# Graph attention layer on 8 cores: another order of the opening (weights in one padded transfer, longer zero run, value products ahead of the slots)

### What is the reference?

```python
def ref(x, wq, wv, bv, wt, bt, gamma, beta, bn_mean, bn_var):   # wv = wt = adj
    x_q = einsum('dc,bcn->bnd', wq, x)           # 32 queries, x: (128, 128, 1024) f32
    x_k = einsum('dc,bcn->bdn', wq, x)           # keys = queries, turned
    attn = softmax(einsum('bnd,bdm->bnm', x_q, x_k), axis=-1)      # 1024 x 1024 a map
    attn = attn / (1e-9 + attn.sum(axis=1, keepdims=True))
    x_v = einsum('dc,bcn->bdn', wv, x) + bv[None, :, None]
    x_r = einsum('bdn,bnm->bdm', x_v, attn)
    t = einsum('dc,bcn->bdn', wt, x - x_r) + bt[None, :, None]
    t = (t - bn_mean) * rsqrt(bn_var + 1e-5) * gamma + beta        # per channel
    return x + relu(t)
out = layernorm(x + ref(x, ...), axis=-1)
```

### Which lines change?

Only the opening and the first slots of the second stage are touched; the same products are made, of the same sizes.

- The query weights (96 columns) and the six vectors travel in one transfer, padded to 128 columns (512 bytes a row), instead of two of 384 and 24 bytes a row.
- Products of zeros: 10, 4 and 3 in the three places, instead of 7, 8 and 2. The second place is now behind the turn of the adjacency matrix.
- VectorE: the batch norm's scale is made before the splits of the queries, so that three of these stand back to back; `adj_sT_neg` moves to ScalarE, `adj_scaled` to GpSimd, and the rounding of map 1 (`x_hi`) from ScalarE to GpSimd.
- The two products that fold the weights stand ahead of the first scores instead of behind them.
- The first half of the values of map 0 goes to the two attention banks and no longer to `turn_ps`, so it waits for no split of the queries.
- The other operations of the start slots are placed in other slots; the first quarter and more of the attention of map 1 moves into slots 14 and 15.

```diff
-        WARM = (7, 8, 2)
+        WARM = (10, 4, 3)
+        def values_home(b, half):
+            if (b, half) == (0, 0):
+                return att_ps[:, :, :].rearrange("p g (n w) -> p (g n) w", n=2)
+            return turn_ps[:, :].rearrange("p (n w) -> p n w", n=4)
...
             sp.dma_start(x_sb[:, 0, HALVES[0]], x[0][:, HALVES[0]]).then_inc(first_half_loaded, 16)
-            sp.dma_start(wq_sb[:, :], wq_rep).then_inc(wq_loaded, 16)
+            sp.dma_start(weights_sb[:, :], weights).then_inc(weights_loaded, 16)
             sp.dma_start(x_sb[:, 0, HALVES[1]], x[0][:, HALVES[1]]).then_inc(x_loaded[0], 16)
-            sp.dma_start(vec[:, :], vectors).then_inc(vec_loaded, 16)
...
# GpSimd
+            pool.wait_ge(adj_loaded, 16)
+            pool.wait_ge(bn_chain, 2)
+            pool.tensor_tensor(adj_scaled[:, :], adj_sb[:, :], bn_scale[:, 0:1].broadcast_to([P, C]),
+                               ALU.mult).then_inc(adj_scaled_done, 1)
+            pool.wait_ge(x_loaded[1], 16)
+            pool.wait_ge(x_hi_done, 2)
+            pool.tensor_copy(x_hi[:, 1, :], x_sb[:, 1, :]).then_inc(x_hi_done, 2)
...
# ScalarE
             act.copy(w_hi[:, C:2 * C], att_ps[:, 0, 0:C]).then_inc(w_hi_done, 1)
-            round_x(1)
+            act.activation(adj_sT_neg[:, :], att_ps[:, 0, 0:C], ACT.Copy, scale=-1.0).then_inc(neg_copied, 1)
             act.wait_ge(const_mm, 3)
...
             for t in range(START_SLOTS):
-                if t == 15:
-                    copy_pair(PROJECTED, 0)
                 exponent(t // NB, t % NB)
-                if t == 1:
+                if t == 0:
                     copy_vt(0, 0)
-                if t == 3:
+                if t == 2:
                     copy_vt(0, 1)
...
# VectorE
+            dve.wait_ge(weights_loaded, 16)
+            dve.tensor_scalar(bn_veps[:, :], vec[:, VAR:VAR + 1], EPS_BN, None, ALU.add).then_inc(bn_chain, 1)
             split_first_x(0)
...
+            dve.wait_ge(bn_inv_done, 1)
+            dve.scalar_tensor_tensor(bn_scale[:, :], vec[:, GAMMA:GAMMA + 1], 0.5, bn_inv[:, :],
+                                     ALU.mult, ALU.mult).then_inc(bn_chain, 1)
             split_first_x(1)
...
             split_q(0, 0, 0)
             split_q(0, 1, 0)
-            dve.wait_ge(bn_chain, 4)
-            dve.scalar_tensor_tensor(bn_scale[:, :], vec[:, GAMMA:GAMMA + 1], 0.5, bn_inv[:, :],
-                                     ALU.mult, ALU.mult).then_inc(bn_chain, 1)
-            dve.wait_ge(adj_loaded, 16)
-            dve.wait_ge(bn_chain, 5)
-            dve.tensor_scalar(adj_scaled[:, :], adj_sb[:, :], bn_scale[:, 0:1], None, ALU.mult).then_inc(made_const, 1)
-            dve.tensor_tensor(bn_part[:, :], bn_diff[:, :], bn_scale[:, :], ALU.mult).then_inc(bn_chain, 1)
             split_q(0, 1, 1)
             adj_parts()
+            product_low_part()
             for t in range(START_SLOTS):
                 row_max(t // NB, t % NB)
                 if t == 0:
-                    product_low_part()
                     split_q(0, 0, 1)
...
                 if t == 12:
+                    row_recip(1, 0)
                     combine(0, 0)
+                    combine(0, 1)
...
# TensorE
             keep_warm(WARM[0])
-            project_first()
-            keep_warm(WARM[1])
-            pe.wait_ge(made_const, 4)
+            project_first(0)
+            project_first(1)
+            pe.wait_ge(made_const, 3)
+            pe.wait_ge(adj_scaled_done, 1)
             pe.transpose(att_ps[:, 0, 0:C], adj_scaled[:, :], ident[:, :]).then_inc(const_mm, 1)
+            keep_warm(WARM[1])
+            pe.wait_ge(neg_copied, 1)
+            pe.wait_ge(bv_spread, 1)
+            pe.matmul(att_ps[:, 1, 0:C], adj_sb[:, :], adj_sT_neg[:, :], start=True, stop=True).then_inc(const_mm, 1)
+            pe.matmul(att_ps[:, 1, C:2 * C], bv_cols[:, :], adj_sT_neg[:, :], start=True,
+                      stop=True).then_inc(const_mm, 1)
             keep_warm(WARM[2])
             for t in range(START_SLOTS):
                 scores(t // NB, t % NB)
-                if t == 0:
-                    pe.wait_ge(neg_copied, 1)
-                    pe.matmul(att_ps[:, 1, 0:C], adj_sb[:, :], adj_sT_neg[:, :], start=True, stop=True).then_inc(const_mm, 1)
-                    pe.matmul(att_ps[:, 1, C:2 * C], bv_cols[:, :], adj_sT_neg[:, :], start=True,
-                              stop=True).then_inc(const_mm, 1)
                 if t == 1:
                     values_and_adj(0, 0)
+                if t == 2:
+                    values_and_adj(0, 1)
                 if t == 3:
-                    values_and_adj(0, 1)
+                    attend_first(0)
                 if t == 4:
-                    attend_first(0)
+                    project(1)
                 if t == 5:
-                    project(1)
+                    attend_first(1)
...
                 if t == 12:
                     attend_first(7)
+                    project(2)
                 if t == 13:
-                    project(2)
-                if t == 14:
                     attend_first_rest(0)
                     attend_first_rest(1)
+                if t == 14:
                     attend_first_rest(2)
+                    attend_first_rest(3)
+                    attend(1, 0, slice(0, NB // 2))
                 if t == 15:
-                    attend_first_rest(3)
+                    values_adj_queries(PROJECTED, 0)
+                    attend(1, 0, slice(NB // 2, NB))
+                    attend(1, 1, slice(0, NB // 2))
+                    values_adj_queries(PROJECTED, 1)
```

More of the change, by code:

```diff
@@ L44, with attention_kernel @@
 BV, BT, GAMMA, BETA, MEAN, VAR = range(6)
-def attention_kernel(nc, x, adj, wq_rep, vectors, shuffle, q_shuffle, out):
+QUERIES = 32
+def attention_kernel(nc, x, adj, weights, shuffle, q_shuffle, out):
     B, C, N = x.shape
-    REP = wq_rep.shape[1]
-    D = REP // 3
+    D = QUERIES
+    REP = 3 * D
     NB = N // P
@@ L77, in attention_kernel @@
         adj_sb = sb("adj_sb", [P, C])
-        wq_sb = sb("wq_sb", [P, REP])
-        vec = sb("vec", [P, 6])
+        weights_sb = sb("weights_sb", [P, P])
+        wq_sb = weights_sb[:, 0:REP]
+        vec = weights_sb[:, REP:P]
         zeros = sb("zeros", [P, P])
@@ L136, in attention_kernel @@
         bn_chain = sem("bn_chain")
+        bn_inv_done = sem("bn_inv_done")
+        bv_spread = sem("bv_spread")
+        adj_scaled_done = sem("adj_scaled_done")
         const_mm = sem("const_mm")
@@ L433, in round_x, with round_q @@
                 act.copy(x_hi[:, b % 2, cols], x_sb[:, b % XSLOTS, cols]).then_inc(x_hi_done, inc)
-            def round_q(b):
+            def round_q(b, half, side):
                 cuts, inc = parts_of(b)
[L438 to L441, removed]
+                cols = cuts[half]
+                act.wait_ge(q_done, 2 * b + inc * (half + 1))
+                act.copy(queries[:, b % 2, side, cols], turn_ps[0:REP, cols]).then_inc(q_rounded, inc)
             def copy_vt(b, half):
                 act.wait_ge(vt_done, copies_to(b, 4 * half + 4))
-                act.copy(vt[:, b, half * 4:half * 4 + 4, 0:2 * C],
-                         turn_ps[:, :].rearrange("p (n w) -> p n w", n=4)).then_inc(vt_copied, 1)
+                act.copy(vt[:, b, half * 4:half * 4 + 4, 0:2 * C], values_home(b, half)).then_inc(vt_copied, 1)
             def copy_pair(b, i):
@@ L504, in _ @@
             round_x(0, 0)
-            act.wait_ge(wq_loaded, 16)
+            act.wait_ge(weights_loaded, 16)
             act.copy(wq_hi[:, :], wq_sb[:, :]).then_inc(wq_hi_done, 1)
             round_x(0, 1)
-            round_q(0)
+            round_q(0, 0, 0)
+            round_q(0, 0, 1)
+            round_q(0, 1, 0)
+            round_q(0, 1, 1)
             act.wait_ge(const_mm, 1)
             act.copy(w_hi[:, C:2 * C], att_ps[:, 0, 0:C]).then_inc(w_hi_done, 1)
-            round_x(1)
+            act.activation(adj_sT_neg[:, :], att_ps[:, 0, 0:C], ACT.Copy, scale=-1.0).then_inc(neg_copied, 1)
             act.wait_ge(const_mm, 3)
@@ L534, in _ @@
                 if t == 12:
-                    round_q(2)
-            act.wait_ge(bn_chain, 7)
+                    round_q(2, 0, 0)
+                    round_q(2, 0, 1)
+                if t == 14:
+                    copy_pair(PROJECTED, 0)
+                if t == 15:
+                    copy_pair(PROJECTED, 1)
+                    copy_pair(PROJECTED, 2)
+            act.wait_ge(bn_chain, 5)
             for s in range(1, LAST):
                 for k in range(NB):
+                    exponent(s + 1, k)
                     if s == 1 and k == 0:
-                        copy_pair(PROJECTED, 1)
-                        copy_pair(PROJECTED, 2)
-                    if s == 1 and k == 1:
                         copy_pair(PROJECTED, 3)
-                    exponent(s + 1, k)
                     if k == 6 and s + 2 < B:
@@ L623, in norm_shift @@
             def norm_shift():
```

(103 more changed lines are left out.)

46 lines of the change are left out of this document (20 added, 26 removed).

### What does the profiler show before the change?

How to read it: one execution, slowest core, us unless ns; L and a number is a source line. 1 busy time by engine, 2 the same in 40 slices (tenths; PEclk the granted TensorE clock), 3 DMA queues, 4 the chain that set the end, 5 groups by cost and what they waited for, 6 DMA issues and landing times.

```text
span 368.1 us, 8386 instructions; the slowest of 8 cores (366.5 to 368.1 us)
## 1 busy us (share of the span) xinstructions
PE 355.4 (97%) x2761; PEld 339.1 (92%) x2761; DVE 284.1 (77%) x567; ACT 240.1 (65%) x378; POOL 158.2 (43%) x141
## 2 busy tenths in 40 slices
PE   6799999999999999999999999999999999999991
PEld 5689899999999999999999999999999999999991
DVE  2876875687878888787888788788877978898655
ACT  4687956766758586666767666675867667475410
POOL 1244513645554434455543445555343455331442
PEclk9999999999999999999999999999999999999998
DMA  6300015146564734556273564636255452622112
GB/s 172 126 4 2 0 60 127 46 151 136 167 146 99 208 129 160 128 186 160 87 220 95 172 136 182 144 134 178 90 174 171 156 133 116 172 101 73 60 60 115
DMA packets 28556, 45.77 MB, mean 124 GB/s; under 512 B 3424, under 2 KB 20704, under 8 KB 28512
## 3 DMA queue, kind: packets, MB, share of 16 engines
q1 hardware_dynamic: 28368, 44.96, 42.0%
q10 hardware_dynamic: 144, 0.26, 0.2%
HBM read 26.07 MB, written 19.14 MB: 123 GB/s over the span
## 4 chain that ended last, share of the span: by engine, by line
PE 92%; DVE 3%; issue 1%; DMA 1%; ACT 1%; POOL 0%; POOLq 0%; DVEq 0%; SPq 0%; ACTq 0%
PE att_ps L896 60%; PE score_ps L851 16%; PE turn_ps L885 4%; PE turn_ps L887 4%; PE turn_ps L886 4%; DMA wq_sb<-wq_rep 1%; DVE neg_max L602 1%; PE turn_ps L869 1%; PE score_ps L836 1%; DVE y_sb L687 1%; PE turn_ps L870 1%; PE turn_ps L871 1%; DVE last_stats L702 0%; ACT probs L476 0%; PE turn_ps L826 0%
## 5 line engine op out<-in xcount | busy, mean ns | idle before, releaser
L896 PEld LDWEIGHTS att_ps<-values,probs 128*128 128x128 f32 x2048 | 248.1, 191 | 11.4 <-issue 0.8
L896 PE MATMUL att_ps<-values,probs 128*128 128x129 f32 x2048 | 250.1, 274 | 0.2 <-POOL values L358 0.2
L476 ACT ACTIVATE probs<-score_ps,neg_max 128x1024 f32<-128x1024 f32 x128 | 142.7, 1115 | 96.3 <-DVE neg_max L602 96.2
L602 DVE TENSOR_REDUCE neg_max<-score_ps 128x1 f32<-128x1024 f32 x128 | 155.8, 1217 | 30.0 <-PE score_ps L851 28.6
L851 PE MATMUL score_ps<-queries 96*128 96x512 f32 x256 | 86.7, 420 | 1.3 <-ACT probs L476 1.1
L365 POOL TENSOR_TENSOR y_sb<-y_sb,x_sb 128x1024 f32<-128x1024 f32 x15 | 35.4, 2363 | 83.9 <-ACT y_sb L486 83.1
L335 POOL TENSOR_TENSOR x_lo<-x_sb,x_hi 128x1024 fp32r<-128x1024 f32 x15 | 35.4, 2362 | 62.6 <-ACT x_hi L433 62.6
L342 POOL TENSOR_TENSOR vt<-vt,value_bias 128x512 f32<-128x512 f32 x32 | 40.8, 1274 | 19.6 <-ACT vt L445 19.6
L655 DVE SCALAR_TENSOR_TENSOR pre<-att_ps,col_inv,vt 128x128 f32<-128x128 f32 x128 | 37.7, 345 | 6.4 <-DVE col_inv L646 2.9
L851 PEld LDWEIGHTS score_ps<-queries 96*128 96x128 f32 x256 | 39.7, 190 | 2.6 <-issue 2.2
L358 POOL TENSOR_TENSOR values<-vt,values 128x256 f32<-128x256 f32 (+1 forms) x45 | 33.5, 758 | 8.6 <-DVE values L636 8.6
(11 more groups left out here) (82 smaller groups left out, 211.1 us busy)
## 6 DMA issues: line engine op xcount, KB each, us to landing
x_sb<-x SPq DMA_DIRECT2D x15, 512.0 KB, 4.0
out<-y_sb SPq DMA_DIRECT2D x15, 512.0 KB, 2.7
shuffle<-squares SPq DMA_DIRECT2D x14, 512.0 KB, 4.2
shuffled<-shuffle SPq DMA_DIRECT2D x56, 128.0 KB, 3.3
q_stage<-q_shuffle SPq DMA_DIRECT2D x39, 128.0 KB, 4.4
queries<-q_shuffle SPq DMA_DIRECT2D x39, 128.0 KB, 4.3
q_shuffle<-q_parts SPq DMA_DIRECT2D x13, 256.0 KB, 2.2
x_sb<-x SPq DMA_DIRECT2D x2, 256.0 KB, 3.7
```

The lines of the kernel that those rows point to most:

```text
L476: act.activation(to, score, ACT.Exp, bias=neg_max[:, p, k:k + 1], accum_out=row_sum[:, p, k:k + 1]).then_inc(exp_done, 1)
L602: dve.tensor_reduce(neg_max[:, b % 2, k:k + 1], score_ps[:, k % 2, :], AX.X, ALU.max, negate=True).then_inc(max_done, 1)
L896: done = pe.matmul(att_ps[:, (b * NO + g) % 2, at:at + VW], probs[:, b % 2, i, j * P:(j + 1) * P], values[:, b % 2, i, :], start=(i == 0 a ...
```

### How long did it take before?

| | us |
|---|---|
| time, median of 3 runs | 371.0 (370.52 to 371.38) |
| profiled execution, its own time | 369.68 |
| span of the profiled core (slowest of 8; 366.5 to 368.1) | 368.1 |
| TensorE matmul busy | 355.4 (97%) |
| VectorE busy | 284.1 (77%) |
| ScalarE busy | 240.1 (65%) |
| GpSimd busy | 158.2 (43%) |

### What happened to the run time?

The edit saved 0.54% of the run time.

| kernel | time, median | before beside it | ratio, 95% interval |
|---|---|---|---|
| the change | 368.9 us | 370.8 us | 0.9946 (0.992 to 0.9972) |
| the change, a second time, another chip | 369.3 us | 370.5 us | 0.9968 (0.9956 to 0.998) |

The change makes the kernel faster, by 1.9 us in the first measurement and by 1.2 us in the second. Disturbed executions, in which a die ran at a lower clock, are left out of all times here.

A forecast was written before the change was run, and what follows sets the result against it. TensorE, full from 20 us, was taken as the bound, so only earlier gaps and zero products counted. Values 1.6 us plus earlier exponentials 0.2, less new waits 0.4, gave 1.4 us less: 369.6 us, 368.7 to 371.1 in 8 of 10 cases.

The forecast's parts named there:

- The main cause: TensorE before 20 us: second half of the values made in the gap before chunk 3's scores, banking some 1.6 us.
- made in one gap: Second half of the values, from 18.39 to about 20.0 us, made in the gap before chunk 3's scores at 17.49 us.
- The premise that nothing can be gained or lost behind 20 us: TensorE from 20 us has no gap (20 to 25 us busy 5.00 of 5.00), same products before and after.
- The step on the start of the first scores: First scores in the opening move from 11.85 to perhaps 11.5 us, with the folding products now ahead of them.
- the projection's start would stay: Opening: the queries' projection starts where it did, since three more zero products fill the wait for the weights.
- the folding would: Before the first scores: splits back to back start about 0.6 us earlier, but folding limits the scores to perhaps 11.5 us.
- The step on the zero products: Start of the kernel: three more zero products fill the wait for the weights, so the projection's start stays.
- The term for new waits: 0.4 us taken back: chunk 0's attention waiting for scaled values, attention banks waiting for VectorE's two combines in slot 12.
- the strongest way to a slower kernel: Slot 12 combines and denser ScalarE delay exponentials; over 1.6 us of gaps at 20 to 50 us, 371.8 us; slower chance 0.08.

### Why was the prediction right, and which of its steps missed?

**The main cause is the one that was forecast: TensorE's waits in the opening are filled with the values of map 0.** From the first row maximum to the 25th (the first of map 3) every core takes 59.53 us with the change and 61.40 before, 1.87 us less. About 0.2 us of that is only moved, as the folding products now stand ahead of the first row maximum, so 1.65 us are gained. The prediction had put 1.6 us on it, by the length of the second half of the values, read as 18.39 us to about 20.0; the scores behind it start at 19.88 us, so its length is 1.49 us. Taking parts away shows what carries it. A core is called slow where its TensorE runs at the lower of its two clock levels, with products of 512 columns 0.43 us apart and not 0.23:

| kernel | 25th minus first row maximum, cores that are not slow between them |
|---|---|
| before | 61.40 us |
| changed kernel up to the first scores, slots and places of the values as before | 61.18 us |
| changed kernel without the attention banks | 60.25 us |
| changed kernel with the later slots of before | 59.66 us |
| changed kernel | 59.53 us |

The front's 0.22 us is the moved work. The slots bring 0.93 us, of which 0.13 us belongs to slot 12 and later, and the attention banks 0.72 us. The kernel without the banks took 370.4 us, a ratio of 0.9986 to before, and had waits of 1.03 and 0.78 us back ahead of the values. The banks with the slots of before were not tried, so how much each is worth without the other is not shown.

**The second half of the values is not made in one gap, as the prediction had it.** The gap of 1.14 us ahead of chunk 3's scores is shorter than the 1.49 us of work. Before, TensorE waited ahead of the first half (0.62 us in the profiled core, for the low part of the weights), ahead of chunk 3's scores (1.14 us) and ahead of the second half (0.20 us). After, it waits for 0.91 us ahead of chunk 2's scores and for 0.17 us ahead of the attention of chunk 0. From the first row maximum to the 13th its idle time is 2.18 us before and 1.24 us after, in the mean of the cores; the distance shrank by 1.68 us. Of the difference 0.2 us is the moved folding; the other half microsecond stands in the profile as busy time. A part of it is next to the waits: behind the one that ends at 14.22 us in the profiled core of before the second product starts 0.19 us after the first, the third 0.12 us after the second. The rest was not traced.

**The premise that nothing can be gained or lost behind 20 us missed both ways.** Up to the 22nd row maximum the new order of slot 12 and later gains 0.86 us over the old one, where the profile shows no gap to fill; then a new wait of 0.47 us, at 64.27 us, for the low part of x (`x_lo`, made by GpSimd) takes 0.70 us back. Between the two scores around it stand the same products in both kernels, and they take 3.84 us with the wait and 3.13 us without.

**The step on the start of the first scores missed.** It was said that they move from 11.85 to perhaps 11.5 us. The profiled core did move so, to 11.61, but it was the wrong core to read: its TensorE ran at the slow level, products 0.43 us apart, until 10.3 us. In the mean of the cores the first scores start at 11.10 us before and at 11.39 after, 0.3 us later. The prediction also held that the projection's start would stay; in the mean it starts at 5.29 us before and at 5.68 after. Behind it TensorE waits for `adj_sT_neg` (0.76 us in the profiled core), and only then come the folding products (10.51 us), three zero products and the scores (11.61 us). How the 0.3 us divides between the two is not shown. The splits of the queries, which end at 10.7 us in its profiled core, no longer set the start; the prediction had said that the folding would.

**The step on the zero products was thin.** It was said that three more only fill the wait for the weights. They do more, since the slowest core sets the time. With seven in the changed kernel, TensorE ran at its slow level (products of 512 columns 0.43 us apart, not 0.23) on five cores of eight before the first scores, and the kernel took 370.2 us, a ratio of 0.9987 to before, where the changed kernel's two ratios are 0.9946 and 0.9968. Alone they gain nothing: the kernel before with ten zero products took 370.5 us, as before beside it. In its profiled execution four cores fell to the slow level at 18 to 22 us, behind TensorE's gaps, and lost 1.5 us each. With the whole change no core was slow after 7.5 us in two profiled executions; ten zeros are no guarantee, as with the later slots of before one core of eight was slow from 7.6 to 11.0 us.

That is a second part of the gain. A mean granted clock of 0.989 or less stands in the profiled executions only with cores that had a slow stretch. Beside the second measurement 11 of 14 executions of before have such a core, in 10 of them as the slowest of the eight; of the changed kernel's 48 cores in six executions none is one. This is read from the clocks, and its share of the gain was not separated. The Trainium skill, in "TensorE: Matmul & The Clock Gate", section "Part 1: The HAM clock gate", tells of two levels, 1.2 and 2.4 GHz, set by how busy TensorE has lately been; the granted clock of 0.50 in the slow stretch and 1.00 beside it agrees, and so do the 0.43 and 0.23 us.

**The term for new waits had the wrong ones.** It was put at 0.4 us, for the attention of chunk 0 and for the two combines in slot 12. The first shows as 0.17 us at 17.97 us; for the combines no wait stands in the trace, and so the strongest way to a slower kernel, the two combines in one slot, did no harm. Not named was the wait for `x_lo`, which alone costs 0.70 us:

```profile
30.19 0.70 PE L871 MATMUL score_ps<-queries 96*128 96x512 f32 x2 [0.17 <-ACT probs L490]
64.27 0.37 PE L905 MATMUL turn_ps<-w_hi,x_hi 128*128 128x288 f32 x1 [0.47 <-POOL x_lo L351]
```

**What the prediction did not see is the end of the kernel.** Of the 1.49 us by which the last normalisation starts earlier in the profiled executions, 1.0 us is given back behind it: 4.9 us to the end of the span on the cores, 3.9 before. The change has three instructions fewer on VectorE and one fewer on SyncE, and an 8 KB transfer of instructions that used to be over before the last store now falls into it. With four idle waits, which restore both counts, it is 4.0 us again and the kernel takes 368.0 us, 1.2 us less than the changed kernel beside it. The Trainium skill, in "DMA: Bandwidth & Descriptors", section "Queues, rings and completion order", says that each DMA engine takes turns between the queues it has work for, a packet at a time; the last packets agree with one DMA engine that fell behind: 7 start in the final 0.7 us on every core, where before had 71 or more, and 144 packets on 16 engines are 9 each. The trace does not tell which engine took a packet, so this stays an inference. Whether the transfer serves VectorE or SyncE was not separated.

So the forecast of 369.6 us, 1.4 us less, came near the measured 1.9 and 1.2 us with its main term of the right size, and in part by luck: what it left out has opposite signs, the microsecond at the end against it, the slow stretches that vanish for it.

**The padded transfer** shows no gain of its own: ScalarE begins to round the weights at 4.8 us in the mean of the cores before and at 5.0 us after. The Trainium skill, in "DMA: Bandwidth & Descriptors", section "Specifications", puts the least size at full rate at 512 bytes; for this one transfer of 128 rows the mean did not get better by reaching it. The transfer alone was not tried, and the start of the rounding differs by more than that between the cores of one execution (4.4 to 5.6 us before).

### What carries over to other kernels?

Fill a wait of the busiest engine with work that has its inputs already, and give that work a buffer of its own if a shared one is all that holds it back; here 0.72 us came from two idle banks. A wait can cost more than the idle time that the profile shows for it (0.70 us for 0.47), so compare the distance of two marks behind equal work. On several cores read a term from all of them, since the profiled one can be the odd one (a slow clock until 10.3 us here), and judge zero products by the slowest core and together with the gaps behind them. After a gain at the front look at the tail as well: here four instructions fewer went with a transfer of code inside the last store.

### What did the runs show of the hardware that was not expected?

- A gap pattern that is equal on all cores throws only some of them to the slow clock: four of eight in the kernel before with ten zero products, where TensorE was busy for 1.65 to 1.67 us of the stretch from 3 to 6 us behind the first row maximum on all eight. A stretch lasted 3.4 us as a rule and cost 1.2 to 1.5 us.
- Ahead of the first recorded rise the clock column shows 1.00 whatever the level: in the profiled core of before it reads 1.00 from the start, while the products tell the slow level by their 0.63 us in place of 0.44.
- A wait that the profile shows as 0.47 us of idle TensorE made the stretch around it, with the same products, 0.70 us longer. The other 0.23 us stands in the profile as busy time.
- Code travels by DMA queues beside the data. With one 8 KB instruction packet inside a store of 512 KB the store ended 1.0 us later, and four idle waits early in the program moved the packet out again; the kernel took 1.2 us less.
